# One value block projected a step earlier, and twelve more warm-up products, in a two-layer gated cross-attention block

## What was changed

`WARMUPS` goes from 22 to 34. Value part 6 is projected at the end of step 6 of stage A, ahead of the last tile's softmax transpose on TensorE, and no longer in stage B's first step. VectorE copies it out behind the weight scale in step 7; the test in front of the copy loop keeps it from being copied at that step's usual place.

```diff
-WARMUPS = 22
+WARMUPS = 34
 KV_PARTS = (("k", 0), ("k", 1), ("v", 0), ("k", 2), ("v", 1), ("k", 3), ("v", 2), ("v", 3))
-KV_AT = (-1, 0, 1, 3, 4, 5, 16, 16)
+KV_AT = (-1, 0, 1, 3, 4, 5, 6, 16)
@@ VectorE, step_a
-                if t - 1 in KV_AT:
+                if t - 1 in KV_AT and t < NT - 1:
                     for n in range(len(KV_PARTS)):
                         if KV_AT[n] == t - 1 and KV_PARTS[n][0] == "v":
                             v_out(n)
@@ VectorE, step_a, t == NT - 1
                     nc.vector.tensor_scalar(WSC[:, 0:2], PB[2][:, 0:2], 1.0 / (D * FF * QB), None,
                                             ALU.mult).then_inc(wsc, 1)
+                    v_out(6)
@@ VectorE, step_b
-                if t == 0:
-                    v_out(6)
                 h_product(t, p, 1)
                 if t == 0:
                     v_out(7)
@@ TensorE, step_b
                 gate_up(t, p, 0)
                 if t == 0:
-                    kv(6)
                     pe.wait_ge(wsc, 1)
```

## The program it belongs to

```python
x = x + tanh(g_xattn[0]) * L0_xattn(layernorm(x), ctx, mask_b)      # stage A: softmax attention, 8 blocks of 128 rows
x = x + tanh(g_ffn[0])   * L0_ffn(layernorm(x), w1, w2, w3)         # stage B: sign weights, 8-bit activations
x = x + tanh(g_xattn[1]) * L1_xattn(layernorm(x), ctx, mask_i, ...) # stage C: 16 heads
x = x + tanh(g_ffn[1])   * L1_ffn(layernorm(x), w_gate, w_up, w_down)  # stage D
# inside L1_xattn, from the context alone:
k = ctx @ Wk.T + bk
v = ctx @ Wv.T + bv
# inside L0_ffn: the weight scale, one number for each matrix
w_q = sign(w) * mean(abs(w))
```

## The kernel as it stood

| | |
|---|---|
| median of three runs | 234.0 us (232.61 to 234.36) |
| the profiled execution | 232.27 us, its span 230.4 us |
| mean granted TensorE clock | 0.992 of full |
| busy: TensorE / VectorE / ScalarE / GpSimd | 92% / 69% / 59% / 54% |

### Profiler output for the unedited kernel

The page is one execution under the profiler, slowest core; times in us unless marked ns, Lnnn a source line. Parts: engine busy times, 40 slices in busy tenths (PEclk is TensorE's granted clock), DMA queues, the critical chain, the costliest instruction groups (busy, mean ns, idle before and its releaser), DMA issues.

```text
span 230.4 us, 4684 instructions
## 1 busy us (share of the span) xinstructions
PE 211.3 (92%) x1688; PEld 172.7 (75%) x1688; DVE 157.9 (69%) x393; ACT 135.3 (59%) x290; POOL 124.6 (54%) x196
## 2 busy tenths in 40 slices
PE   8799978989999989878899999999999999999993
PEld 8657646768887777756787887667878788888882
DVE  0767997678899999866369897879655323543234
ACT  2145977787887878698777878545543223233230
POOL 3454773567888685571638798999669100000000
PEclk9999997999999999999999999999999999999999
DMA  4999404450000000000000000000000000020002
GB/s 131 371 389 372 143 3 179 185 182 3 0 1 3 0 0 1 3 0 0 3 3 4 0 6 3 3 0 0 3 0 0 4 0 0 0 94 0 0 0 91
DMA packets 9574, 12.56 MB, mean 54 GB/s; under 512 B 1104, under 2 KB 8016, under 8 KB 9552
## 3 DMA queue, kind: packets, MB, share of 16 engines
q1 hardware_dynamic: 9120, 12.07, 14.9%
q10 hardware_dynamic: 432, 0.20, 0.5%
HBM read 11.22 MB, written 1.05 MB: 53 GB/s over the span
## 4 chain that ended last, share of the span: by engine, by line
PE 33%; POOL 10%; DVE 5%; issue 2%; ACT 2%; DVEq 0%; POOLq 0%
PE PB L1482 17%; PE PB L1502 8%; POOL WLO L449 3%; POOL X L499 2%; PE PB L1404 1%; PE PB L1426 1%; POOL X L504 1%; PE PB L1373 1%; PE PB L1331 1%; POOL RSTD L485 1%; PE PB L1386 1%; POOL HB L496 1%; DVE HB L858 1%; POOL RSTD L341 1%; PE PB L1396 1%
## 5 line engine op out<-in xcount | busy, mean ns | idle before, releaser
L1482 PE MATMUL PB<-SGN,WHI 128*128 128x512 f32 x128 | 40.4, 397 | 0.0
L816 DVE TENSOR_TENSOR QM<-SIL,PB 128x512 f32<-128x512 f32 (+1 forms) x17 | 11.0, 655 | 28.2 <-ACT SIL L1151 28.2
L1482 PEld LDWEIGHTS PB<-SGN,WHI 128*128 128x128 f32 x128 | 23.1, 188 | 4.6 <-issue 0.4
L1151 ACT ACTIVATE SIL<-PB 128x512 f32<-128x512 f32 (+1 forms) x17 | 9.6, 574 | 28.7 <-PE PB L1482 28.7
L1290 PE MATMUL PB<-SGN,XQH 128*128 128x512 f32 x64 | 26.2, 410 | 0.0
L1502 PE MATMUL PB<-WHI,SGN 128*128 128x256 f32 x128 | 25.8, 284 | 0.4 <-DVE SGN L824 0.4
L1290 PE MATMUL PB<-SGN,XQL 128*128 128x512 f32 x64 | 25.8, 403 | 0.0
L1482 PE MATMUL PB<-SGN,WLO 128*128 128x512 f32 x64 | 25.2, 394 | 0.0
L442 POOL TENSOR_TENSOR HBQ<-HB,HSD 128x512 f32<-128x512 f32 x16 | 16.7, 1046 | 14.2 <-ACT HB L1057 14.2
L341 POOL TENSOR_TENSOR RSTD<-MVS,MHALF 128x1 f32<-128x1 f32 x24 | 13.4, 560 | 15.6 <-DVE MVS L541 15.6
L1502 PEld LDWEIGHTS PB<-WHI,SGN 128*128 128x128 f32 x128 | 20.7, 188 | 1.2 <-DVE SGN L824 0.6
(11 more groups left out here) (140 smaller groups left out, 551.6 us busy)
## 6 DMA issues: line engine op xcount, KB each, us to landing
WRAW<-w_dram SPq DMA_DIRECT2D x3, 1024.0 KB, 11.3
WRAW<-w_dram SPq DMA_DIRECT2D x1, 2048.0 KB, 7.3
X<-x_dram SPq DMA_DIRECT2D x2, 512.0 KB, 6.5
CTXT<-ctxt_dram SPq DMA_DIRECT2D x2, 512.0 KB, 8.0
CTX<-ctx_dram SPq DMA_DIRECT2D x2, 512.0 KB, 8.1
WRAW<-wd_dram SPq DMA_DIRECT2D x1, 1024.0 KB, 5.6
out_dram<-X SPq DMA_DIRECT2D x4, 256.0 KB, 2.2
WQK<-wqkvo_dram SPq DMA_DIRECT2D x1, 512.0 KB, 7.7
```

Source lines behind the costliest of these rows:

```text
L816: nc.vector.tensor_tensor(GU[:, b, cols], SG[:, b, cols], PB[2 * b + 1][:, cols], ALU.mult).then_inc(d_g, 1)
L1482: mm = nc.tensor.matmul(PB[2 * b + m][:], wcol(w_part, m, c, j), act_part[:, c, g * TG:(g + 1) * TG], start=(c == 0 and i == 0), stop=(c = ...
```

## Expected

TensorE, running its instructions in order, was taken to set the pace. 234.0 us plus 1.4 for the longer warm-up minus 2.2 for the moved block gave 233.2 us, 231.4 to 235.2 in 8 of 10 cases.

## Measured

Run time went down by 1.0%.

| | before | after |
|---|---|---|
| median (nine executions each, in turns) | 234.36 us (232.61 to 234.74) | 231.46 us (230.46 to 231.92) |
| ratio after to before | | 0.990, 95% interval 0.987 to 0.993 |
| the profiled execution | 232.27 us, span 230.4 | 231.35 us, span 229.6 |
| granted clock, profiled execution | 0.992 | 1.000 |
| granted clock, all executions | 0.975 to 0.993 (36, beside later runs) | 0.997 to 1.000 (9) |

The change makes the kernel about 1% faster. The two profiled executions differ by only 0.92 us, the medians by 2.9: the profiled one of before was quicker than all others of its kernel.

The account below looks back on a forecast made before the run.

Parts of the forecast that it names:

- The moved block: Between the first gate and up halves: 1.73 us leaves TensorE, fuller clock adds; 3.1 us at most, 2.2 us likely gain.
- The first SiLU: After the first gate and up half: could start only about 1.06 us sooner, then waiting for the table load.
- The first transposes of hidden values: In the second stage: they already wait for GpSimd, so not all of the 3.1 us gets through.
- the strongest way to a slower kernel: TensorE, early, idles some 2 us for rounded hidden values; the clock falls there, about 1.5 us lost: 235.8 us.
- The longer warm-up: At the start: 12 more products take 2.6 us against a 1.18 us hole; first transpose 1.4 us later, nothing regained.

## Review

### Why the prediction was right in the moved block and wrong in the warm-up

The forecast was 233.2 us with a range of 231.4 to 235.2, and a chance of 0.73 for a change within 1%. The ratio was 0.990 and the time 231.46 us, inside the range by 0.06 us, which is luck as much as foresight: the direction was right, but the gain was about three times the 0.8 us forecast: 0.990 of 234.36 us is 2.3 us less, and the medians differ by 2.9.

**The main cause.** The moved value block, not the warm-up, makes the kernel faster. TensorE idled for 1.78 us ahead of the last softmax transpose of the first attention and then ran partly at 1.2 GHz, so that the first eight gate and up products took 2.83 us instead of 1.95. The moved block fills that hole, and no longer stands between the first gate and up halves of the second stage. With the block moved and the warm-up unchanged the kernel took 0.989 to 0.990 of the time before, practically the whole 0.990 of the change. Two parts make it up. With the hole filled by a duplicate of the block, and the block left at its old place, the ratio was 0.994, 1.4 us: that is the clock. The rest is the block's own time, gone from the second stage. It takes 1.73 us there, of which 1.2 (between two traces) to 1.7 us (231.63 against 229.89, the means of executions with a clock of 0.996 or more) come through. Between traces, each counted from its first transpose, the two parts are 1.3 and 1.2 us. In all 36 executions of the kernel before whose clock is on record it was 0.993 or less; in the 15 of the change it was 0.997 or more.

**The moved block: the term was right, a little low.** The prediction said that 1.73 us of TensorE leave the second stage, that the full hole could give about 1.4 us of clock (0.9 for the eight products and an estimated 0.5 ahead of them), and that 2.2 us of these 3.1 would get through. Without the longer warm-up 2.3 to 2.6 us did (0.990 and 0.989 of 233.3 and 233.5 us), and between the traces, counted from each first transpose, 2.5 us. From the last softmax transpose to the end of the eight products it was 4.81 us before and 3.63 us with the hole filled, so the clock's part there is 1.2 us in these traces.

**The first SiLU: right.** It was to start only about 1.06 us sooner, for then ScalarE's load of its function table ends last. Counted from the first transpose it starts at 30.01 us instead of 31.08, 1.07 us sooner, and waits for nothing of TensorE.

**The first transposes of hidden values: taken for a firmer limit than they were.** They waited for GpSimd before, and the strongest way to a slower kernel was to be that TensorE comes early, idles some 2 us there and loses the clock. It idles 0.52 us there and 0.22 us for VectorE just before, and the clock stays at 2.4 GHz. GpSimd had waited 2.76 us for ScalarE's rounding, which stood in order behind a SiLU that waited 1.49 us for TensorE. The chain began with TensorE, so it moved with it, until ScalarE's own list of work was the limit: GpSimd's wait is 0.84 us in the trace of the change.

**The longer warm-up: the step that failed.** It was said to cost 1.4 us, and "as the clock there is full already, nothing comes back". The delay is real: the first transpose starts 1.66 us later in the trace. (The twelve products more took 3.01 us between the two traces, not the 2.6 of the forecast; but the same 22 products took anything from 6.54 to 7.62 us in four traces.) That nothing comes back is what failed. With the block moved, 22 products gave a mean of 231.02 us over 15 executions, and a sixteenth took 233.47; 34 gave 231.17 over 15. Side by side on one occasion it was 231.06 us over 11 (231.27 with the slowest) against 230.86 over 6. The net cost is not to be told from nothing. The single trace that the prediction went by showed an execution in which the 1.18 us of idle time behind the 22 products did no harm. In others the first tile of x comes later or the warm-up ends sooner. In one with 22 products and the block moved, 2.52 us of idle time followed the 22 products, the granted clock was 0.72 from 9 to 15 us, and the span was 230.2 us; in one of the same kernel with 0.98 us of idle time it was 228.0. Of the 2.2 us between them 0.67 are the later first transpose (10.06 against 9.39) and 1.5 the clock: from the first scores to the second it took 14.78 - 11.02 = 3.76 us, against 2.24. Nine of the 15 executions with 22 products had a clock of 0.990 to 0.993 and a mean of 231.77 us; the six others had 229.89. With 34 products none fell so far. So the longer warm-up costs 1.3 us (231.17 against 229.89) beside an execution that keeps its clock, and spares 1.9 us (231.77 against 229.89) in the nine of fifteen that lose it, 1.1 us in the mean. That these nine all lost it behind the warm-up is inferred from one trace and from the groups' vanishing with a longer warm-up. With 28 products both are had: 230.05 to 230.54 us in six executions, never under 0.996.

The Trainium skill, page "TensorE: Matmul & The Clock Gate", section "What's actually happening", says that the low clock is the default, that activity releases it, and that the point where it rises shifts from run to run. The traces agree on the shift: the same 22 products ended at 7.54, 8.12, 8.41 and 8.63 us. Their end and the arrival of x set the size of the hole behind them.

**The size of the whole, then:** 2.3 to 2.6 us from the block, and about nothing against it from the warm-up (the means put it between 0.4 us for it and 0.15 against it) instead of 1.4.

**What stays open.** The longer warm-up alone, without the moved block, left the time as it was (ratio 1.0006, interval 0.997 to 1.004), but in three of ten executions the clock was 1.000 although the 1.8 us hole ahead of the last softmax was presumably there, as the edit does not touch it; in the 35 compared executions of the kernel before that never happened. Whether this is chance or the time at which the hole comes was not tried. Nor do the runs tell how far the two levels of the kernel before (about 233.0 us at 0.992 to 0.993, 234.5 at 0.982 to 0.985) come from the hole at the start and how far from a longer stretch at 1.2 GHz behind the later one. The one traced execution at 0.985, with the longer warm-up alone, had all of it behind the later hole: 6.8 us at 1.2 GHz, against 3.4 in the trace of before at 0.992. The pure fall at the start was seen in one trace only; of the other executions only time and clock are known.

### What to carry to other kernels

Where TensorE has a hole and the rows behind it are long for their shape, the hole costs clock besides its length: filling it with work from a crowded stage brought 2.3 to 2.6 us here, 1.4 of them clock. Do not size a warm-up by a single trace: compare its end with the arrival of the first operand over several executions, and try the shortest that still closes the gap (of 22, 28 and 34 products, 28 here). And before a wait is taken for a limit, follow the waiting engine's own queue back: if it starts at the engine that the change makes faster, the limit moves along, until another list of work ends last.

### What the runs showed of the hardware

- Idle stretches of TensorE of 1.78, 1.79 and 2.52 us each came with a fall to 1.2 GHz, between about 0.2 us before their end and 0.7 us behind it; those of 0.98 and 1.18 us behind the warm-up did not, nor did those of 0.87 and 1.05 us later in each of the eight traces.
- The same hole cost different amounts: with 1.78 us of idle time the eight products took 2.83 us (3.4 us in all at 1.2 GHz), with 1.79 us 3.56 us (6.8 us in all), and 1.94 us where the hole was full.
- The arrival of x varied between executions: VectorE started on it between 5.34 and 6.11 us. With the block moved and 22 products the kernel's times lie in two groups about 1.9 us apart, which the granted clock of each execution (0.998 to 1.0, or 0.990 to 0.993) tells apart; one of sixteen took 233.47 us, at 0.985.
